# Expert weights cast on their way into the chip, by eight groups of five blocks, and a token list made by one-hot products

### Which function is being tuned?

```python
xk = x * time_mix_k + xx * (1 - time_mix_k)      # xx: x shifted by one token; xv, xr alike
k, v, r = xk @ Wk.T, xv @ Wv.T, xr @ Wr.T
kv = k * v
state = kv_t + exp(time_decay) * state           # scan over the tokens
o = r_t * (time_first * kv_t + state)
x = layernorm(x + (layernorm(o) * ln_g + ln_b) @ Wo.T)

scores = sigmoid(x @ gate_w.T)                   # 8 experts
_, sel = top_k(scores + expert_bias, 2)
for e, (wu, wd) in enumerate(experts):           # wu 2048 x 1024, wd 1024 x 2048
    w_t = sum(where(sel == e, top_scores, 0))
    acc += square(relu((x * w_t[:, None]) @ wu.T)) @ wd.T
x = layernorm(x + acc)
```

### Which lines change?

The bf16 copy of the weights in DRAM and the 32 transfers that made it are gone; the loads read the fp32 weights and cast them on their way into the slots. The 40 blocks are now 8 groups of five: groups 0 to 3 hold a unit of four and one of one, groups 4 to 7 two units of two and one of one, and the table of units gives each expert one group where its rows fit. The two sets of slots alternate by group. A unit whose expert already lies in its slots gets row numbers beyond the end (OUTSIDE), and its transfers are issued with a bounds check that leaves such rows out. Expert 0 and expert 1 are loaded without the table: expert 0 from the last tile of the mixer on, quarter by quarter as the mixer's weights come free. The token list is made on chip: VectorE makes one-hot matrices of each token's place, and TensorE's products of them sum up the list, without DRAM. In a unit the ReLU is done over 512 columns whatever its width (3 PSUM banks for up instead of 2, one for the transposes instead of 2), and gathers are done by group: five blocks at a time, behind the weight loads of the group after. The waits are written in another way and are the same otherwise.

```diff
-TABLE = {4: 0, 2: 4, 1: 12}
 NBLK = 40
-ORDER = [(w, k) for r in range(4) for w, k in ((2, 2 * r), (1, 2 * r), (2, 2 * r + 1), (4, r), (1, 2 * r + 1))]
+NGRP = 8
+GBLK = 5
+GROUPS = [[(4, g), (1, g)] for g in range(4)] + [[(2, 2 * g - 8), (2, 2 * g - 7), (1, g)] for g in range(4, 8)]
+ORDER = [unit for group in GROUPS for unit in group]
 NLIST = len(ORDER)
 WIDTH = [w for w, _ in ORDER]
 FIRST = [sum(WIDTH[:_n]) for _n in range(NLIST + 1)]
 PLACE = [BASE[w] + w * k for w, k in ORDER]
-COLUMN = [TABLE[w] + k for w, k in ORDER]
-assert FIRST[NLIST] == NBLK
+OFGROUP = [g for g, group in enumerate(GROUPS) for _ in group]
+MEMBERS = [[n for n in range(NLIST) if OFGROUP[n] == g] for g in range(NGRP)]
+INSET = [[n for n in range(NLIST) if OFGROUP[n] % 2 == s] for s in range(2)]
+TURN = [INSET[OFGROUP[n] % 2].index(n) for n in range(NLIST)]
+COLUMN = [(NLIST // 2) * (OFGROUP[n] % 2) + TURN[n] for n in range(NLIST)]
+PIECES = [4 * w for w in WIDTH]
+PFIRST = [sum(PIECES[:_n]) for _n in range(NLIST + 1)]
+OUTSIDE = 16384
+assert FIRST[NLIST] == NBLK and all(FIRST[m[0]] == GBLK * g for g, m in enumerate(MEMBERS))
...
-    wb_d = nc.dram_tensor("wb", [NE * 8 * 128, QE // 2], BF16, kind="Internal").ap()
...
+            def tokens(t, bank, first):
+                for h in range(8):
+                    eng.wait_ge(*at("v_hot", t, h))
+                    for part in (1, 2):
+                        ins = T_.matmul(P[bank][:, first:first + 128], HOT[:, (h % 4) * 384:(h % 4) * 384 + 128],
+                                        HOT[:, (h % 4) * 384 + part * 128:(h % 4) * 384 + part * 128 + 128],
+                                        start=(h == 0 and part == 1), stop=(h == 7 and part == 2))
+                    ins.then_inc(*up("p_tok", t, h))
...
             def rows_t(blk):
                 eng.wait_ge(gsem[blk % RING], 16 * (blk // RING + 1))
-                if blk >= 2:
-                    wait("a_xt", blk - 2)
+                if blk >= 1:
+                    eng.wait_ge(*at("a_xt", blk - 1))
                 for k in range(KC):
-                    ins = T_.transpose(PB[2 + blk % 2][:, k * 128:(k + 1) * 128],
+                    ins = T_.transpose(PB[3][:, k * 128:(k + 1) * 128],
                                        XG[:, blk % RING, k * 128:(k + 1) * 128], IDB)
                 ins.then_inc(*up("p_xt", blk))
             def weights(n, quarter):
-                eng.wait_ge(wsem[4 * (n % 2) + quarter], 32 * (n // 2 + 1))
-                return SLOT[4 * (n % 2) + quarter]
-            def up_group(n):
-                cols = 128 * WIDTH[n]
-                wait("a_xt", FIRST[n + 1] - 1)
-                for hb in range(HC):
-                    if hb % 8 == 0:
-                        w = weights(n, hb // 8).rearrange("p (k m) -> p k m", k=KC)
-                    if hb >= 2:
-                        wait("a_relu", n, hb - 2)
-                    elif n > 0:
-                        wait("a_relu", n - 1, HC - 2 + hb)
-                    for k in range(KC):
-                        ins = T_.matmul(P[hb % 2][:, 0:cols], w[:, k, (hb % 8) * 128:(hb % 8 + 1) * 128],
-                                        XTT[n % 2][:, k, 0:cols], start=(k == 0), stop=(k == KC - 1))
-                    ins.then_inc(*up("p_up", n, hb))
+                s = OFGROUP[n] % 2
+                eng.wait_ge(wsem[4 * s + quarter], 32 * (TURN[n] + 2))
+                return SLOT[4 * s + quarter]
+            def up_unit(n):
+                cols, g = 128 * WIDTH[n], OFGROUP[n]
+                off = 128 * (FIRST[n] - GBLK * g)
+                each = 4 // WIDTH[n]
+                eng.wait_ge(*at("a_xt", FIRST[n + 1] - 1))
+                for piece in range(PIECES[n]):
+                    q = PFIRST[n] + piece
+                    if q >= 3:
+                        eng.wait_ge(*at("a_relu", q - 3))
+                    for i in range(each):
+                        hb = piece * each + i
+                        if hb % 8 == 0:
+                            w = weights(n, hb // 8).rearrange("p (k m) -> p k m", k=KC)
+                        for k in range(KC):
+                            ins = T_.matmul(P[q % 3][:, i * cols:(i + 1) * cols],
+                                            w[:, k, (hb % 8) * 128:(hb % 8 + 1) * 128],
+                                            XTT[g % 2][:, k, off:off + cols], start=(k == 0), stop=(k == KC - 1))
+                    ins.then_inc(*up("p_up", q))
             def down_block(n, b):
                 blk = FIRST[n] + b
+                off = 128 * (blk % GBLK)
+                if b == 0:
+                    eng.wait_ge(*at("v_h", PFIRST[n + 1] - 1))
                 if blk >= 2:
-                    wait("v_yb", blk - 2)
+                    eng.wait_ge(*at("v_yb", blk - 2))
                 for half in range(2):
                     w = weights(n, 2 + half).rearrange("p (k m) -> p k m", k=HC)
                     for k in range(HC):
-                        ins = T_.matmul(P[4 + 2 * (blk % 2) + half], HT[:, k, b * 128:(b + 1) * 128],
+                        ins = T_.matmul(P[4 + 2 * (blk % 2) + half], HT[:, k, off:off + 128],
                                         w[:, k, :], start=(k == 0), stop=(k == HC - 1))
-                    ins.then_inc(*up("p_dn", n, b, half))
-            wait("v_tab", "idx")
-            for blk in range(WIDTH[0]):
+                    ins.then_inc(*up("p_dn", blk, half))
+            eng.wait_ge(*at("v_tab", "idx"))
+            for blk in range(GBLK):
                 rows_t(blk)
-            for n in range(NLIST):
-                up_group(n)
-                for b in range(WIDTH[n]):
-                    if n + 1 < NLIST:
-                        for r in range(WIDTH[n + 1]):
-                            if r * WIDTH[n] // WIDTH[n + 1] == b:
-                                rows_t(FIRST[n + 1] + r)
-                    if b == 0:
-                        wait("v_h", n, HC - 1)
-                    down_block(n, b)
+            for g in range(NGRP):
+                for n in MEMBERS[g]:
+                    up_unit(n)
+                    for b in range(WIDTH[n]):
+                        down_block(n, b)
+                        if g + 1 < NGRP:
+                            rows_t(FIRST[n] + b + GBLK)
...
+            def hots(t, some):
+                for h in some:
+                    off = (h % 4) * 384
+                    if h >= 4:
+                        eng.wait_ge(*at("p_tok", t, h - 4))
+                    elif t > 1:
+                        eng.wait_ge(*at("p_tok", t - 1, h + 4))
+                    V.tensor_scalar(HOT[:, off:off + 128], IOTA, RQ[:, 8 + h:9 + h], None, ALU.is_equal)
+                    V.tensor_scalar(HOT[:, off + 128:off + 256], IOTA, RQ[:, h:h + 1],
+                                    128.0 * (4 * t - 4 + h % 4), ALU.is_equal, ALU.mult)
+                    V.tensor_scalar(HOT[:, off + 256:off + 384], IOTA, RQ[:, h:h + 1], c("token", 0, 1),
+                                    ALU.is_equal, ALU.mult).then_inc(*up("v_hot", t, h))
+            def table(t, bank, first):
...
+            def relu(q):
+                eng.wait_ge(*at("p_up", q))
+                if q >= 2:
+                    eng.wait_ge(*at("v_h", q - 2))
+                S.activation(RE[q % 2], P[q % 3], AF.Relu).then_inc(*up("a_relu", q))
...
-            def scatter(t):
-                if t == 1:
-                    eng.wait_ge(sem["d_pad"], 16)
-                for j in range(4):
-                    n = 4 * t - 4 + j
-                    for i, di in enumerate((DI1, DI2)):
-                        wait("v_dst", t, "i", i)
-                        G.indirect_dma_start(tok_d, bass.IndirectOffsetOnAxis(di[:, n:n + 1], 0),
-                                             c("token", n, n + 1), None
-                                             ).then_inc(sem["d_sc"], 16)
-            def convert(i):
-                G.dma_start(wb_d[256 * i:256 * i + 256, :], wx_d[256 * i:256 * i + 256, :]
-                            ).then_inc(sem["d_wb"], 16)
+            last_row = G.to_reg(NE * 8 * 128 - 1)
+            def first_load(s, quarter):
+                q = 4 * s + quarter
+                for k in range(2):
+                    row = 1024 * s + 256 * quarter + 128 * k
+                    G.dma_start(SLOT[q][:, k * 4096:(k + 1) * 4096], wx_d[row:row + 128, :]
+                                ).then_inc(wsem[q], 16)
             def load(n, quarter):
-                q = 4 * (n % 2) + quarter
-                if n >= 2:
-                    wait(*(("p_up", n - 2, 7), ("p_up", n - 2, 15), ("p_dn", n - 2, WIDTH[n - 2] - 1, 0),
-                           ("p_dn", n - 2, WIDTH[n - 2] - 1, 1))[quarter])
+                g = OFGROUP[n]
+                q = 4 * (g % 2) + quarter
+                if TURN[n] == 0:
+                    eng.wait_ge(wsem[q], 32)
+                else:
+                    b = INSET[g % 2][TURN[n] - 1]
+                    if quarter < 2:
```

(170 more changed lines are left out.)

489 lines of the change are left out of this document (262 added, 227 removed).

### What did one profiled run look like?

One profiled execution on the slowest core, in us unless ns is written; L12 is line 12 of the kernel. 1 busy time (PEld: TensorE's weight loads), 2 busy tenths in 40 slices (PEclk: granted clock), 3 DMA queues, 4 the chain that ended last, 5 costly groups with the idle time before them and its releaser, 6 DMA issues.

```text
span 1822.1 us, 17741 instructions; the slowest of 8 cores (1733.7 to 1822.1 us)
## 1 busy us (share of the span) xinstructions
PE 990.4 (54%) x5973; PEld 552.6 (30%) x5973; DVE 503.3 (28%) x1194; ACT 329.7 (18%) x628; POOL 377.9 (21%) x362
## 2 busy tenths in 40 slices
PE   0619516802780117700123068997898799889920
PEld 0204203401340003400022046454645554555410
DVE  3587305500640005200022012213222321212247
ACT  0001103200320004100031012311321222223126
POOL 2122102001230003000021233223223231331045
PEclk9957657855885558855565579999999899999965
DMA  9459998999999998999900699969966984897067
GB/s 226 108 92 118 118 118 135 122 118 125 143 120 114 87 22 99 113 114 71 45 24 1 61 320 332 345 217 334 329 222 230 326 318 172 303 315 305 24 201 266
DMA packets 48056, 312.13 MB, mean 171 GB/s; under 512 B 6880, under 2 KB 7264, under 8 KB 24288
## 3 DMA queue, kind: packets, MB, share of 16 engines
q0 software_dynamic: 34000, 264.38, 68.2%
q1 hardware_dynamic: 13968, 46.62, 12.9%
HBM read 361.32 MB, written 90.26 MB: 248 GB/s over the span
## 4 chain that ended last, share of the span: by engine, by line
PE 35%; another core or an unknown queue 32%; issue 9%; DVE 8%; DMA 8%; ACT 3%; POOL 3%; DVEq 0%; ACTq 0%; POOLq 0%; SPq 0%
PE U L391 15%; PE U L380 15%; DMA F<-xt 3%; DMA W<-xr 3%; PE U L218 2%; POOL W L1026 2%; ACT F L967 2%; DMA tok<-CONST,DI 1%; DVE F L421 1%; PE U L238 1%; POOL tok L1036 1%; DVE W L444 1%; DVE F L797 1%; PE U L361 1%
## 5 line engine op out<-in xcount | busy, mean ns | idle before, releaser
L380 PE MATMUL U<-F,W 128*128 128x256 bf16 (+2 forms) x2560 | 313.5, 283 | 73.5 <-ACT F L967 46.3
L218 PE MATMUL U<-F,W 128*128 128x512 bf16 x896 | 230.9, 421 | 132.0 <-DVE W L509 63.5
L391 PE MATMUL U<-W,F 128*128 128x512 bf16 x1280 | 280.1, 379 | 12.6 <-DVE F L797 11.1
L312 PE MATMUL U<-W 128*128 128x512 bf16 x256 | 82.4, 498 | 372.9 <-DVE W L509 372.9
L380 PEld LDWEIGHTS U<-F,W 128*128 128x128 bf16 x2560 | 218.5, 103 | 169.4 <-issue 89.0
L1053 POOL DMA_INDIRECT W<-wb,WIDX x160 | 152.0, 950 | 428.9 <-PE U L380 201.9
L967 ACT ACTIVATE F<-U 128x128 bf16<-128x128 f32 (+2 forms) x320 | 121.1, 384 | 499.2 <-PE U L380 402.9
L218 PEld LDWEIGHTS U<-F,W 128*128 128x128 bf16 x896 | 93.9, 106 | 260.0 <-issue 198.8
L391 PEld LDWEIGHTS U<-W,F 128*128 128x128 bf16 x1280 | 123.6, 98 | 161.2 <-issue 15.8
L797 DVE TENSOR_TENSOR F<-F 128x128 bf16<-128x128 bf16 (+2 forms) x320 | 92.2, 292 | 273.1 <-ACT F L967 230.3
L509 DVE SCALAR_TENSOR_TENSOR W<-U,SMALL,W 128x1024 f32<-128x1024 f32 x16 | 20.5, 1283 | 506.3 <-POOL W L1026 503.6
(11 more groups left out here) (160 smaller groups left out, 639.9 us busy)
## 6 DMA issues: line engine op xcount, KB each, us to landing
wb<-wx POOLq DMA_DIRECT2D x32, 2048.0 KB
F<-xt SPq DMA_DIRECT2D x5, 2052.0 KB, 35.0
y<-F SPq DMA_DIRECT2D x40, 256.0 KB
W<-xr SPq DMA_DIRECT2D x16, 512.0 KB, 141.5
out<-W SPq DMA_DIRECT2D x16, 512.0 KB
W<-wo SPq DMA_DIRECT2D x1, 4096.0 KB, 31.9
x<-W SPq DMA_DIRECT2D x16, 256.0 KB
F<-x POOLq DMA_DIRECT2D x1, 4096.0 KB, 17.9
```

Of the source, the lines that this page charges most:

```text
L218: ins = T_.matmul(P[bank], w[:, kc, mc * 128:(mc + 1) * 128], x[:, kc, :], start=(kc == 0), stop=(kc == KC - 1))
L312: ins = T_.matmul(P[2 + 2 * (j % 2) + n], O[:, kc, j * 128:(j + 1) * 128], WOT[:, kc, n * 512:(n + 1) * 512], start=(kc == 0), stop=(kc == ...
L380: ins = T_.matmul(P[hb % 2][:, 0:cols], w[:, k, (hb % 8) * 128:(hb % 8 + 1) * 128], XTT[n % 2][:, k, 0:cols], start=(k == 0), stop=(k == K ...
L391: ins = T_.matmul(P[4 + 2 * (blk % 2) + half], HT[:, k, b * 128:(b + 1) * 128], w[:, k, :], start=(k == 0), stop=(k == HC - 1))
```

### How long did it take before?

| | us |
|---|---|
| measured, median of 3 | 1794.18 (1790.2 to 1794.34) |
| span of the profiled execution | 1822.1 |
| TensorE busy (matmul) | 990.4 |
| TensorE weight loads | 552.6 |
| VectorE busy | 503.3 |
| ScalarE busy | 329.7 |
| GpSimd busy | 377.9 |

### Did it help?

Faster: a run takes 20.7% less time than it did.

The changed kernel takes 1421.59 us (1420.27 to 1440.96), the kernel before 1794.26 us beside it; the ratio is 0.7928, with a 95% interval of 0.7911 to 0.7946: 373 us less. The forecast was 1430 us.

A forecast was written before the change was run, and what follows sets the result against it. Before, DMA waits (casts sharing queues) bound the mixer and TensorE the experts. 1794 - 450 (mixer) - 33 (routing) + 100 (experts) = 1411, set to 1430 us; range 1315 to 1550.

The forecast's parts named there:

- The casts go: minus 450: Mixer: without the 32 weight casts sharing queues with its small loads, the last residual sum comes near 480 instead of 930 us.
- 80 us of TensorE and 88 us a tile: Mixer: each of three remaining tiles holds roughly 80 us of TensorE work, 88 us with the norm's serial steps.
- The list through DRAM: minus 33: Routing: the 43.3 us wait for the token list through DRAM becomes some 10 us of one-hots and products.
- Plus 100 net in the experts' stage: Experts: queue-order stalls of about 100 us in six groups and 30 at the start; wider ReLUs may save 30.
- 1411, say 1430: Whole kernel: the terms sum to 1411 us; 1430 if the clock or a mixer tile gives back less.
- The way to the other side: Experts' loads: bounds check saves no transfer time, all 20 units read 16.8 MB, kernel near 1950 us; slower had chance 0.03.

### Why the time was right, and which steps were not

**The main cause.** The mixer's small loads shared the 16 DMA engines with the casts of the weights and the scatters of the token list, and the change takes both away. The loads of the residual's rows landed 141.5 us after their issue before, and 3.7 us after it now. The mixer's end moved from 904.9 to 472.3 us (means of the cores), 433 us by the traces, of which up to 25 may not come from the change. The experts' stage gives 110 us back and the routing gains 42; the kernel takes 373 us less. With the 32 casts of the weights put back alone into the changed kernel, the mixer ended at 803.8 us and the kernel took 1739.51 us instead of 1421.59.

**"The casts go: minus 450."** The size held (433), the attribution failed, and that the sum came out all the same is luck. The prediction put all of it down to casts that share the queues with the mixer's loads; they are 332. Nor is it one queue: casts and mixer's loads stand in two, which shared the engines packet for packet, 81 of 26 KB to 82 of 2 KB in 20 us of the trace before. The other 76 to 101 us lie with the token list, whose numbers were scattered to DRAM 4 bytes at a time between the casts. With the scatters of the first two routed tiles left out of the kernel before, it took 1701.5 us beside 1789.35, and the mixer ended 92 to 117 us sooner. The trace before had shown it: two stretches of 60 us with DMA fully busy at 23 and 33 GB/s. I had read a busy share of 97% as one cause and hadn't looked at the GB/s beside it. The Trainium skill, "DMA: Bandwidth & Descriptors", section "Specifications", says that transfers below 512 B don't reach the line rate because of a read-modify-write. The trace agrees in direction: in the first stretch the 273 packets of the scatters' queue carried 0.04 MB in 8.0% of the engines' time. But 93.1% of it went to the mixer's own packets beside them, some 2.5 us each. Why those became so slow no run shows.

**"80 us of TensorE and 88 us a tile."** Right: from 200 to 480 us TensorE is busy 232.7 us, three tiles and the end of one, and the last residual sum starts at 474.8 us on the slowest core against the 480 I had worked out. The granted clock of these stretches rose from 0.66 and 0.68 to 0.88. Before, TensorE stood idle in the mixer for up to 140.3 us at a time, and where it did (840 to 900 us) the granted clock was 0.50, which is 1.2 GHz.

**"The list through DRAM: minus 33."** 42. The 43.3 us wait of TensorE for the list is gone; one-hots, their products and a longer table take less than the 10 us that I allowed.

**"Plus 100 net in the experts' stage."** It was 110, right in size partly by luck, as errors cancel. The prediction had 130 us of waits less 30 us that wider ReLUs save. What held: fp32 loads of about 53 us for each expert (from 660 to 713 us, one expert in the trace after), once for each, under 80 us of products; a queue in which rows and left-out loads stand behind the next expert's load; 32.8 us at the start, where I had said 30: there TensorE waits for the left-out load of expert 0's last quarter, which stands behind expert 1's.

What failed there: the waits for rows came to 75.5 us where I had put 100, and I missed a whole wait of 44.5 us, since the left-out loads of group 1's first unit stand behind expert 2's load, which can't start until group 0 is done. With the 32.8 us that is 152.8 us of waits. With the left-out loads not issued and the rows gathered first, all but 6.2 us of these went, and the kernel took 1264.86 us with the same bytes: the order costs 157 us.

Against that, products and waits of up went from 387.0 to 305.9 us without the one wait for weights, 81 less. That is the slowest core of each kernel; on core 4 it was 323 and 294 us, 29 less. With the wide ReLUs undone alone the kernel took 1450.55 us, 29 more by the medians and 35 by the ratios, as some of what they save lies in the shade of the queue's waits. A term that I had put at nothing belongs to the sum: TensorE's waits ahead of the down products for VectorE's squares rose from 11.1 to 37.3 us. 152.8 - 81 + 26 are 98 of the 106 us by which this stage grew between the slowest cores. Before, the next unit's transposes stood between up and down, and now they stand behind; that this is the reason was not tested.

The Trainium skill, "DMA: Bandwidth & Descriptors", section "Two DMAs through the same engine are not ordered", says that descriptors start in order within one queue of one engine; the runs agree, as far as starting goes: with the rows gathered ahead of the expert's load the waits for rows fell from 75.5 to 6.4 us, and those for the left-out loads still behind a load rose to 28 to 66 us, while the kernel stayed as long (1434.2 us); with these not issued either, both were gone.

**"1411, say 1430."** The 19 us that I put on top of the sum had no row behind them.

**The way to the other side** was that the bounds check saves no transfer time. It saves it: with the row numbers kept inside the tensor, 117.4 MB more were written, GpSimd's queue took 68.7% of 1795.3 us instead of 36.9% of 1420.5, and the kernel took 1796.84 us, what it took before the change. (The page's line on HBM gives 428.43 MB read in both, and 193.55 MB where the left-out loads are not issued; it seems to count what a left-out load would have read, as the DMA time doesn't grow by it.) The condition was rightly chosen, its price of 1950 us too high by 150, as products hide under loads even then.

### What carries over to other kernels?

When a stage is bound by DMA, read the bytes per second beside the busy share, and by queue: engines that are full at a fifth of the rate of the stretch beside it point to another cause than bulk traffic. Here 8 KB scattered by the number cost 91 us. Small loads that TensorE waits for can be held up by large transfers of another queue, as the engines took their packets in turn. A transfer that moves nothing still takes its place in the queue: what TensorE waits for must be issued ahead of the next large load, and a left-out load should not be issued at all, which was worth 157 us here. Judge an edit of the order by its waits and not by its total alone, as a wait taken away in one place may come back in another, and look at more than one core: here four of them halted and four didn't.

### What did the runs show of the hardware that I had not expected?

- 1024 numbers of 4 bytes, scattered in 8 transfers between casts from DRAM to DRAM, went with all DMA engines busy for about 60 us. By the trace 93.1% of that was the time of 356 packets of the mixer's loads, and 8.0% that of the scatters' queue. The last 8 such transfers, with no casts behind them and two loads of weights, landed 26.4 us after the last of them was issued. What the engines do in that time no run shows.
- Two queues with work went on packet for packet: 81 and 82 packets in 20 us of the kernel before, 160 and 160 in 40 us (560 to 600) with the casts put back into the changed kernel.
- Casting cost less on the way into the chip than from DRAM to DRAM: 16.8 MB of fp32 were read in 53 us by the loads, 317 GB/s, 172 GB/s written at a DMA share of 0.99 in the run where every unit reads. From 780 to 800 us of the trace before, where casts to DRAM run, 115 GB/s were written at the same share of 0.99, with 2.4% of the engines' time for the mixer's loads.
- A load that the bounds check leaves out still sends small packets: without the 112 of them the packets under 512 B fell from 19904 to 3776, 144 for each. DMA time that could be told they did not take (524 us of GpSimd's queue with them, 536 without).
- With the rows gathered early, TensorE halted 52 times for 27.4 us in the single-block up products of core 0, whose busy time went from 58.5 to 80.8 us; the granted clock there fell to 0.50 from 652 to 654 us, behind the first halts. Cores 1 to 3 did the same, cores 4 to 7 not at all (58.5 us), though the same gathers are in flight beside the same products. So gathers in flight are not enough to explain it. Nothing in the profile says what TensorE waited for; this stays open.
